# Second layer: all eight blocks of the shared expert ahead of the routed experts

**Profile.** The page is one execution under the profiler, slowest core; times in us unless marked ns, Lnnn a source line. Parts: engine busy times, 40 slices in busy tenths (PEclk is TensorE's granted clock), DMA queues, the critical chain, the costliest instruction groups (busy, mean ns, idle before and its releaser), DMA issues.

```text
span 1556.3 us, 30173 instructions
## 1 busy us (share of the span) xinstructions
PE 1261.5 (81%) x9504; PEld 631.9 (41%) x9505; DVE 1068.2 (69%) x1987; ACT 846.9 (54%) x1348; POOL 348.6 (22%) x345
## 2 busy tenths in 40 slices
PE   6369999899899899997966089469997997799892
PEld 3012222222222222222235088435556533688861
DVE  7599999899799899996346034569997411344456
ACT  5028888788688788885963045342223533345441
POOL 5100000000000000010020734236660077344420
PEclk9559999999999999998995589769998799799996
DMA  5200000000000000049010112410000011122141
GB/s 182 82 22 13 15 18 23 22 22 22 22 20 16 10 22 21 22 104 253 18 55 3 53 49 58 139 65 1 0 0 1 0 52 49 50 58 59 57 123 68
DMA packets 54712, 72.70 MB, mean 47 GB/s; under 512 B 8428, under 2 KB 42220, under 8 KB 54104
## 3 DMA queue, kind: packets, MB, share of 16 engines
q1 hardware_dynamic: 45288, 50.12, 10.1%
q0 software_dynamic: 8464, 20.96, 4.9%
q10 hardware_dynamic: 864, 0.26, 0.1%
HBM read 41.66 MB, written 29.34 MB: 46 GB/s over the span
## 4 chain that ended last, share of the span: by engine, by line
PE 42%; issue 15%; DVE 12%; ACT 11%; POOL 10%; DMA 7%; SPq 1%; DVEq 1%; ACTq 1%; POOLq 0%
PE sums L760 12%; ACT xa L1080 9%; PE pair L782 6%; DVE arena L1250 6%; PE pair L730 6%; POOL sorted_rows L656 6%; DMA routed_outputs<-arena,home 5%; PE pair L905 4%; PE pair L961 4%; PE pair L916 2%; POOL arena L688 2%; PE pair L987 1%; PE turn L744 1%; PE pair L995 1%; ACT o_rows L1035 1%
## 5 line engine op out<-in xcount | busy, mean ns | idle before, releaser
L1250 DVE TENSOR_REDUCE arena<-pair 128x2 f32<-128x1024 f32 x512 | 606.8, 1219 | 80.7 <-PE pair L730 66.7
L1080 ACT ACTIVATE xa<-pair 128x1024 f32<-128x1024 f32 x512 | 520.2, 1022 | 140.5 <-PE pair L782 130.8
L760 PE MATMUL sums<-xa,arena 128*32 128x256 f32 x4096 | 332.9, 397 | 13.6 <-ACT o_rows L1035 9.4
L730 PE MATMUL pair<-arena 48*128 48x512 bf16 x1024 | 209.7, 408 | 58.8 <-DMA arena<-split_parts 20.5
L1142 ACT ACTIVATE arena<-pair,arena 128x128 f32<-128x128 f32 x440 | 125.8, 368 | 197.2 <-PE pair L905 197.2
L782 PE MATMUL pair<-arena 50*128 50x512 bf16 x1024 | 203.3, 394 | 22.2 <-DMA arena<-max_store 9.9
L760 PEld LDWEIGHTS sums<-xa,arena 128*32 128x32 f32 x4096 | 81.3, 108 | 162.3 <-issue 148.3
L905 PE MATMUL pair<-arena 128*128 128x128 f32 x880 | 128.6, 291 | 22.2 <-DVE arena L1464 17.0
L593 POOL COPY arena<-v_all 128x256 f32 (+1 forms) x16 | 6.3, 401 | 621.0 <-PE sums L760 621.0
L664 POOL DMA_INDIRECT routed_outputs<-arena,home x110 | 106.5, 968 | 163.7 <-DVE arena L1468 160.8
L782 PEld LDWEIGHTS pair<-arena 50*128 50x128 bf16 x1024 | 49.2, 93 | 228.6 <-issue 138.1
(11 more groups left out here) (198 smaller groups left out, 1303.4 us busy)
## 6 DMA issues: line engine op xcount, KB each, us to landing
arena<-sorted_rows SPq DMA_DIRECT2D x112, 64.5 KB
sorted_rows<-xb POOLq DMA_DIRECT2D x4, 1548.0 KB, 19.0
arena<-split_parts SPq DMA_DIRECT2D x64, 96.0 KB
arena<-routed_outputs SPq DMA_DIRECT2D x24, 256.0 KB, 3.3
w_s<-in_w SPq DMA_DIRECT2D x2, 2064.0 KB, 10.9
arena<-split_parts SPq DMA_DIRECT2D x64, 64.0 KB
w_s<-in_w SPq DMA_DIRECT2D x2, 2048.0 KB, 16.0
split_parts<-xa SPq DMA_DIRECT2D x8, 384.0 KB, 3.6
```

Of the source, the lines that this page charges most:

```text
L730: last = mm(pairs[pair][:, u, :], q_rows[r][at, t, m * P:(m + 1) * P], k_rows[r][at, t, half * BLOCK:(half + 1) * BLOCK], start=True, stop ...
L760: last = mm(sums_bank[VPAD * h:VPAD * (h + 1), cols], v_quad[r][:, kt, h, :], probs[:, (2 * a + t) % 4, u, cols], start=kt == 0 and part = ...
L1080: nc.scalar.activation(probs[:, (2 * a + t) % 4, :, :].rearrange("p u n -> p (u n)"), pairs[score_pair(first, 2 * a + t)][:, :, :].rearran ...
L1250: nc.vector.tensor_reduce(half_max[r][:, m, 2 * t:2 * t + 2, half:half + 1], pairs[pair][:, :, :], AX.X, ALU.max)\
```

**Timings so far.**

- time before, median of 3: 1561.39 us (1561.05 to 1561.77)
- profiled execution, its own time: 1558.1 us
- its span: 1556.3 us
- busy PE / DVE / ACT / POOL: 81% / 69% / 54% / 22%
- last scatter of rows issued: 1325.40 us
- first matmul of the routed experts (L905): 1331.81 us
- last result of the routed experts (L1468): 1497.47 us

**Computes.**

```python
sh = gelu(einsum('td,sdh->sth', xf, sW1) + sb1)            # 2 shared experts, 128 -> 512
shared = (einsum('sth,shd->std', sh, sW2) + sb2).mean(0)    # 512 -> 128
gates = xf @ rW + rb
topk_vals, topk_idx = top_k(gates, 2)                       # each token to 2 of 8 experts
w = sum(softmax(topk_vals)[:, :, None] * onehot, 1)
h = gelu(einsum('td,edh->eth', xf, W1) + b1)
y = einsum('eth,ehd->etd', h, W2) + b2
out = layernorm(xf + shared + einsum('te,etd->td', w, y))
```

**Patch.** The two shared blocks behind the routed experts move ahead of them, into the loop that computed blocks two to five; the two calls of `combine` become a loop.

```diff
-EARLY_SHARED = BLOCKS // 2 - 1
+SHARED_PAIRS = BLOCKS // 2
 # TensorE
-            with pe.Fori(1, EARLY_SHARED) as j:
+            with pe.Fori(1, SHARED_PAIRS) as j:
                 for p in range(2):
                     shared_block(2 * j + p, p)
                     turn_shared(2 * j + p, p)
-            pe.wait_ge(sy_kept.sem, sy_kept.done(2 * EARLY_SHARED - 1))
+            pe.wait_ge(sy_kept.sem, sy_kept.done(2 * SHARED_PAIRS - 1))
             experts(1)
-
-            pe.wait_ge(y_ready[1].sem, y_ready[1].done(RTILES[1] - 1))
-            for g in range(2 * EARLY_SHARED, BLOCKS):
-                shared_block(g, g % 2)
-            for g in range(2 * EARLY_SHARED, BLOCKS):
-                turn_shared(g, g % 2)
 # ScalarE
-            with act.Fori(1, 2 * EARLY_SHARED) as g:
+            with act.Fori(1, 2 * SHARED_PAIRS) as g:
                 shared_block(g)
             experts(1)
-            with act.Fori(2 * EARLY_SHARED, BLOCKS) as g:
-                shared_block(g)
 # VectorE
-            with dve.Fori(0, EARLY_SHARED) as j:
+            with dve.Fori(0, SHARED_PAIRS) as j:
                 shared_blocks(j)
-            dve.wait_ge(sy_kept.sem, sy_kept.done(2 * EARLY_SHARED - 1))
+            dve.wait_ge(sy_kept.sem, sy_kept.done(2 * SHARED_PAIRS - 1))
             experts(1)
-            combine(1, 0)
-            shared_blocks(EARLY_SHARED)
-            dve.wait_ge(sy_kept.sem, sy_kept.done(BLOCKS - 1))
-            combine(1, 1)
+            with dve.Fori(0, BLOCKS // SET) as j:
+                combine(1, j)
```

**After the run.** Run time went up by 0.57%.

The change took 1570.05 us (median of 5, 1569.3 to 1572.37) against 1561.39 us: 8.66 us slower, a ratio of 1.0057 with a 95% interval of 1.0045 to 1.0068.

The account below looks back on a forecast made before the run. The prediction took the GpSimd row scatter, then the routed experts and combining tail, as bounds. Experts 21.2 us late, less 4 for the clock and 11.6 at the tail, plus 1 for the loop: 6.6 us slower, 1568 us, range 1564 to 1571.

Parts of the forecast that it names:

- The tail: Combining tail: first set's normalization no longer waits 6.45 us for ScalarE, second set saves 5.2 us; together 11.6 us.
- The room under the scatter: Before the routed experts: some 13 us free, a block pair takes 32.26 us, so experts start 21.2 us late.
- the new loop: Around the combining in the tail: the loop may cost 1 us.
- The warm start: Routed experts' first 9 us: TensorE should start at granted clock 1.00 instead of 0.54, saving say 4 us.
- The sum: Whole kernel: 21.2 - 4 - 11.6 + 1 = 6.6 us slower, 1568 us.
- The way to the other side: Moved blocks past the scatter's end: overlap to 13 us each, not 16; delay some 6 us less, time about 1561.5.

**Why the prediction was right, with one term that failed.**

The main cause of the 8.66 us: the last of the two moved blocks ended far behind the scatter of rows under which they were meant to hide, and the routed experts, which stand on the chain that ends last, started 20.8 us later (34.54 us behind the sixth shared block's add, where it was 13.78). The tail returned 10.3 us. With the two blocks left out altogether, the changed kernel ran 10.7 us under the kernel before, at a ratio to it of 0.9928 where the change has 1.0057; the difference, some 20 us, is what they cost ahead of the experts.

- **The room under the scatter.** The forecast said that 13 us were free and a pair of blocks takes 32.26 us, and that the experts would start 21.2 us late. Measured: 20.76 us. Right. With only one block moved the experts started 4.3 us late, and the kernel took 1548.87 us against 1555.55 for the kernel before on the same chip (ratio 0.9947): the first block mostly fits, the second doesn't fit at all (it costs another 16.4 us, about its full length).
- **The tail.** The forecast took 6.45 us of waiting for ScalarE's roots and 5.2 us of evictions, transpositions and adds from the rows, less 1 us for the new loop, 10.6 us in all. Measured: 10.3 us in one profile of the change, 11.5 in a second, 11.4 with the two blocks left out. Right. The two profiles differ by the waits for loads of rows, which no term had: 1.25 us in the second load of the first, 0.34 in the other. The loop cost 0.36 us in the second set of blocks (17.32 us instead of 16.96); were it the same in the first, 0.7 us of the 1 us allowed.
- **The warm start: the step that failed.** The forecast took back 4 us because TensorE, "coming straight from a shared block", "should start at 1.00". It came at 1.00 and did not stay there. Behind the shared block's last matmul TensorE stood idle for 0.94 us until the eviction was done, for 1.00 us until the last add was done, and for 1.25 us until the first tile's transposed rows and weights had been copied; between these it ran five transpositions, 0.99 us in all. The clock then fell to 0.50, the lower of the two levels: the first half microsecond of the matmuls up was granted 0.93, the next 0.50. Their first 9 us held 47 matmuls, where they had held 44. The term measured 0.3 us in one profile of the change and none in the other (165.34 and 165.63 us from first matmul up to last result, 165.66 before), instead of 4. With one more matmul in each gap, which nobody reads, the clock stayed at 1.00, the first 9 us held 69 matmuls (two of them filling), and the experts' stretch shrank from 165.63 to 162.62 us, the time from 1568.92 to 1565.95 us on one chip, with intervals that overlap. So by the traces the start at full clock is worth 3 us, not 4, and this change alone does not get it.
- **The sum.** Without the clock's 4 us the forecast would have read 10.6 us; the stretches of the traces from the sixth add to the last normalization give 10.1 in the first profile of the change (244.64 us against 234.53) and 9.3 in the second (243.81), the medians 8.66 with an interval of 7.0 to 10.6 us (0.45% and 0.68% of 1561.39). The forecast's own 6.6 us lies just under it. Direction and range held; the size was short mainly by the clock.
- **The way to the other side** was that the moved blocks, with the scatter behind them, would overlap to 13 us each. Their adds came 16.2 and 16.0 us apart, with GpSimd idle for the last of them: the scatter did not set the pace. TensorE was busy for 14.6 of the 16 us of the last block, at a granted clock of 1.00.

The Trainium skill, "TensorE: Matmul & The Clock Gate", in its section "A second HAM failure mode: psum-queue depth-cycling", tells of a kernel in which brief idle times between groups of matmuls, frequent enough, make the clock swing between its two levels. The traces agree in part: there is no swing here but a single fall, from 1.00 to 0.50, behind gaps of 0.94, 1.00 and 1.25 us; with a matmul put into the handover's gaps it stayed at 1.00.

**What to carry to other kernels.**

Work that is to be hidden under a transfer costs what sticks out beyond the room there: here 4.3 us for the first block moved, and 16.4 for the second, its full length. Read the room from the time between the last hidden block and the work that waits for the transfer, and move only as many pieces as fit, since here one piece moved won 6.7 us and two lost 8.7. Ahead of forecasting a warm start, look at what TensorE does at the handover itself: a producer that runs at full clock is no promise if the next stage begins with short waits, here of 1.00 and 1.25 us. Compare stretches between the same events of two traces rather than times from the start; here the profiled executions differed by 11.4 us and the medians by 8.7.

**What the runs showed of the hardware that was not expected.**

TensorE's granted clock fell to 0.50 behind the handover, though no idle gap there was longer than 1.25 us; before the change it had fallen just as far over an idle time of 13.14 us. What the fall costs was nearly the same both times: 165.66 us from first matmul up to last result before, 165.34 and 165.63 in the change, 163.04 and 162.62 with the gaps filled. With only one block moved the clock fell to 0.50 as well, behind gaps of 0.84, 0.78 and 1.25 us, and the stretch took 164.62 us. Three filling matmuls were enough; six held the clock as well but pushed the first matmul up back by 0.8 us.

One thing stays open. In the 4.17 us between the shared block's last matmul and the first matmul up TensorE ran nothing but five transpositions. The filling put other matmuls among them and shortened the idle times at once, so no run here tells whether the idle times brought the clock down or that only transpositions ran between them.
